# A second GELU pass on ACT in place of a rounding copy on DVE, in a fused adaLN block on Trainium2

## Chip, cores and metric

The kernel runs on one core of one Trainium2 chip. The metric is the device time of one execution in microseconds; the median of the runs shown counts. One more execution was taken with the hardware profiler, and all rows below come from its trace.

## The reference

One layer works on `x` of shape 4 x 2048 x 256 (batches, tokens, channels). A small product gives six vectors of 256 channels for each batch (`sa, ca, ga, sb, cb, gb`). Cut to what matters here:

```python
h = _layernorm(x) * (1 + ca) + sa
# inside the first half:
h2 = _s4d(_layernorm(h, norm1), ...)          # a causal convolution over tokens, per channel
u  = h + h2
g  = _layernorm(u) * norm2_w + norm2_b
g  = gelu(g @ fc1_w.T + fc1_b, approximate=False)   # 256 -> 1024
x  = x + ga * (u + g @ fc2_w.T + fc2_b)             # 1024 -> 256
# second half:
h = _layernorm(x) * (1 + cb) + sb
x = x + gb * tanh(h @ weight @ aux_weight1 @ aux_weight2 + bias)
```

All tensors are float32. The change is in what lies between the two products of the MLP, the one to 1024 hidden channels (fc1) and the one back to 256 (fc2).

## The kernel before

The tokens are cut into 16 groups of 128 tokens of all 4 batches, 512 tokens each (`G = 16`, `B = 4`). A first stage computes the modulation, the first normalization and the scan of the convolution, a second one the convolution by channel, and the **main loop** does the MLP and the second half. Only the main loop is touched.

The main loop is a software pipeline: step `i` does the MLP of group `i`, the second half of group `i-1` up to its product, and the last operations (bias, tanh, gate, output) of group `i-2`, and prepares the normalized input of group `i+1`. It runs for `i` = -1 to 17 with the first and last steps written out and steps 2 to 13 in a hardware loop. `live(k)` says that a group `k` exists. Each engine has its own program, in an order written out by hand, and the programs meet at semaphores: a producer counts one up, a consumer waits for a value.

Precision is kept by splitting: a float32 tile is taken as a rounded high part (type `fp32r`, with the suffix `_hi`) and a remainder (`_lo`), and a product is the sum of three, hi x hi, hi x lo and lo x hi.

The hidden layer of a group has eight blocks (`MB = 8`) of 128 hidden channels by 512 tokens. For block `m`:

- PE, `fc1(m)` (line 1132 on; its matmuls are recorded as line 1004, a helper): six matmuls of 512 columns into one of two PSUM banks, `f1[:, m % 2]`. It waits until the gelu of block `m-2` is done (`gelu_done`), since that one frees the bank.
- ACT, `gelu(m)` (line 649, its activation is line 653): waits for `fc1_mm`, and for `hid_split` of block `m-2`, which frees one of the two buffers of `gel`; then one activation from PSUM with the bias column into `gel[:, m % 2]`, and counts `gelu_done`.
- DVE, `split_hidden(m)` (line 915): waits for `gelu_done`, and for `fc2_mm` of block `m-4`, which frees one of the four places of the ring `hid_hi`, `hid_lo` (`HID_RING = 4`); then a copy that rounds, `gel` to `hid_hi` (line 920, CAST in the rows), a wait for it, and a subtraction `hid_lo = gel - hid_hi` (line 922, recorded as line 896, the helper `low_part`), which counts `hid_split`.
- PE, `fc2(m)` (line 1143, matmuls at line 1151): waits for `hid_split`, then twelve matmuls of 256 columns, four batches by three products, summed over `m` in `acc`; counts `fc2_mm`.

PE's order in a step, from line 1156: fc1 of blocks 0 to 3, fc2(0), fc1(4), fc2(1), fc1(5), fc2(2), transposes of group `i-1` (`zf`, line 1129), fc1(6), fc2(3), fc1(7), fc2(4), transposes of group `i+1` (`zn`), fc2(5), fc2(6), fc2(7), and the product of the second half for group `i-1`, 24 matmuls with `wf_hi`, `wf_lo`.

ACT's order, from line 662: gelu(0), tanh of group `i-2` (line 667), gelu(1) to gelu(3), the normalization `zf` (line 577), gelu(4), gelu(5), the normalization `zn`, gelu(6), the columns `fT` (line 658) of the first half of the channels, gelu(7), `fT` of the second half, `gT` (line 707).

DVE's order, from line 940: the sums `s1` (lines 946, 948), the bias for the tanh (line 930), split of block 0, statistics of group `i-1`, split of 1, the output sum (line 937), split of 2, statistics of group `i+1`, split of 3, splits of 4 to 7, then the split of `fT` into `f_hi`, `f_lo` and of `gT` into `g_hi`, `g_lo`. POOL does additions and a product of whole groups (lines 527, 534, 547) and the reciprocal roots (line 508).

Of the kernel before, what the change touches and what calls it, by code (L numbers as in the profile page):

```python
# [23 lines left out]
ACT = mybir.ActivationFunctionType  # L24
# [7 lines left out]
HID_RING = 4  # L32
# [4 lines left out]
def adaln_block(nc, x, log_tau, log_dt, mix, D, n1w, n1b, n2w, n2b, fc1_w, fc1_b, fc2_w, fc2_b,  # L37
# [6 lines left out]
    MB = HID // P  # L44
# [12 lines left out]
    with ExitStack() as ctx:  # L57
        def tile(stack, name, shape, dt=F32, side="left"):
            return stack.enter_context(nc.sbuf_tensor(name, shape, dt, side=side))

        def sem(name):
            return ctx.enter_context(nc.semaphore(name))
# [11 lines left out]
        fc1b_c = tile(ctx, "fc1b_c", [P, MB])  # L74
# [79 lines left out]
        gel = tile(ctx, "gel", [P, 2, BANK])  # L154
        hid_hi = tile(ctx, "hid_hi", [P, HID_RING, BANK], F32R)
# [3 lines left out]
        acc, f1, tr, fo = (ps[:, 2 * i:2 * i + 2, :] for i in range(4))  # L159
# [46 lines left out]

        zn_done, zn_tr, gT_done, g_split = sem("zn_done"), sem("zn_tr"), sem("gT_done"), sem("g_split")
        fc1_mm, gelu_done, hid_split, fc2_mm = sem("fc1_mm"), sem("gelu_done"), sem("hid_split"), sem("fc2_mm")
        g_hi_done, hid_hi_done, f_hi_done = sem("g_hi_done"), sem("hid_hi_done"), sem("f_hi_done")
        s1_done, s2_done, xg_done, x2_done = sem("s1_done"), sem("s2_done"), sem("xg_done"), sem("x2_done")  # L210
        zf_done, zf_tr, fT_done, f_split, f_mm = sem("zf_done"), sem("zf_tr"), sem("fT_done"), sem("f_split"), sem("f_mm")
        fb_done, tanh_done, gated, out_done = sem("fb_done"), sem("tanh_done"), sem("gated"), sem("out_done")
# [1 line left out]
        def live(k):  # L214

            return not isinstance(k, int) or 0 <= k < G

        def after(k):

            return not isinstance(k, int) or k >= 0  # L220
# [19 lines left out]
        def pieces(k):  # L240


            return enumerate([slice(0, B // 2), slice(B // 2, B)] if isinstance(k, int) and k == G - 1 else [slice(0, B)])

        def latest(i):

            return isinstance(i, int) and i == G

        def tb_of(k):

            return zn if isinstance(k, int) and k == G - 1 else tb
# [7 lines left out]
        def group(t, k):  # L259

            return t[:, k, :, :] if isinstance(k, int) else t[:, bass.ds(k, 1), :, :].rearrange("p o b c -> p (o b) c")
# [14 lines left out]
        def zfT_block(group_, k, b):  # L276

            if isinstance(group_, int) and group_ == G - 1:
                piece, place = b // (B // 2), k * (B // 2) + b % (B // 2)
                return tr[:, piece, place * P:(place + 1) * P]  # L280
            return fo[:, k, b * P:(b + 1) * P]
# [270 lines left out]
        def _(act):  # L552
# [20 lines left out]
            def normed(out_of, in_of, which, par, done, bs=slice(0, B)):  # L573

                for b in range(bs.start, bs.stop):
                    last = act.activation(out_of[:, b, :], in_of[:, b, :], ACT.Identity,  # L576
                                          bias=nmr[:, par, which, b:b + 1], scale=rstd[:, par, which, b:b + 1])
                last.then_inc(done, 1)
# [39 lines left out]
            for g in range(G):  # L618
                last = act.activation(f_all[top, g, :], f_first[:, :], ACT.Identity,
                                      bias=gk[:, 1, g:g + 1], scale=decay[top, 2, g:g + 1])  # L620
# [27 lines left out]
            def main(i, par):  # L648
                def gelu(m):
                    act.wait_ge(fc1_mm, i * MB + m + 1)  # L650
                    if m >= 2 or after(i - 1):
                        act.wait_ge(hid_split, i * MB + m - 1)
                    act.activation(gel[:, m % 2, :], f1[:, m % 2, :], ACT.Gelu, bias=fc1b_c[:, m:m + 1]).then_inc(gelu_done, 1)  # L653

                def channel_modulated(k, bs=slice(0, B)):

                    for b in range(bs.start, bs.stop):
                        last = act.activation(fT[:, k, b * P:(b + 1) * P], zfT_block(i - 1, k, b), ACT.Identity,
                                              bias=sb_c[:, k, b:b + 1], scale=cb_c[:, k, b:b + 1])
                    last.then_inc(fT_done, 1)  # L660

                if live(i):
                    gelu(0)
                def tanh():
                    for p, bs in pieces(i - 2):
                        act.wait_ge(fb_done, i - 1 + p)
                        act.activation(tb_of(i - 2)[:, bs, :], tb_of(i - 2)[:, bs, :], ACT.Tanh).then_inc(tanh_done, 1)

                if live(i - 2) and not latest(i):
                    tanh()  # L670
                if live(i):
                    for m in range(1, 4):
                        gelu(m)
                if live(i - 1):
                    for p, bs in pieces(i - 1):
                        act.wait_ge(nmr_done[1], i + p)
                        normed(zf, xr[:, 1 - par, :, :], 1, 1 - par, zf_done, bs)
                if live(i):
                    gelu(4)
                    gelu(5)  # L680
                if live(i + 1):
                    act.wait_ge(nmr_done[0], i + 2)
                    normed(zn, group(h, i + 1), 0, 1 - par, zn_done)
                if live(i):
                    gelu(6)
                if live(i - 1):
                    act.wait_ge(zf_tr, i)
                    if isinstance(i, int) and i == 1:
                        act.wait_ge(mod_columns_in, 16 * 2 * KB)
                if live(i):  # L690
                    if live(i - 1):
                        channel_modulated(0)
                    gelu(7)
                    if live(i - 1):
                        channel_modulated(1)
                elif live(i - 1):
                    for p, bs in pieces(i - 1):
                        act.wait_ge(zf_tr, i + p)
                        channel_modulated(0, bs)
                        channel_modulated(1, bs)  # L700
                    tanh()
                if live(i + 1):
                    act.wait_ge(zn_tr, i + 2)
                    if isinstance(i, int) and i == -1:
                        act.wait_ge(columns_in, 64)
                    for k in range(KB):
                        last = act.activation(gT[:, k, :], tr[:, k, :], ACT.Identity,
                                              bias=n2b_c[:, k:k + 1], scale=n2w_c[:, k:k + 1])
                    last.then_inc(gT_done, 1)
# [4 lines left out]
        def _(v):  # L714
# [180 lines left out]
            def low_part(lo, whole, hi, done):  # L895
                v.tensor_tensor(lo, whole, hi.bitcast(F32), ALU.subtract).then_inc(done, 1)  # L896
# [17 lines left out]
            def main(i, par):  # L914
                def split_hidden(m):
                    ring = m % HID_RING
                    v.wait_ge(gelu_done, i * MB + m + 1)
                    if m >= HID_RING or after(i - 1):
                        v.wait_ge(fc2_mm, i * MB + m + 1 - HID_RING)
                    v.tensor_copy(hid_hi[:, ring, :], gel[:, m % 2, :]).then_inc(hid_hi_done, 1)  # L920
                    v.wait_ge(hid_hi_done, i * MB + m + 1)
                    low_part(hid_lo[:, ring, :], gel[:, m % 2, :], hid_hi[:, ring, :], hid_split)

                def biased():
# [26 lines left out]
                if live(i):  # L951
                    split_hidden(0)
# [4 lines left out]
                if live(i):  # L957
                    split_hidden(1)
# [8 lines left out]
                if live(i):  # L967
                    split_hidden(2)
# [250 lines left out]
```

## Time and profile before

| | us |
|---|---|
| median of 3 runs | 726.94 |
| lowest and highest run | 726.21, 729.24 |
| span of the profiled execution, first to last instruction | 726.1 |

The profiled execution's time is its span; what lies around the span is not listed apart, and the span is within 0.2% of the median.

How to read the rows: PE is TensorE's matmuls, PEld its weight loads, which overlap them; DVE is VectorE, ACT ScalarE, POOL GpSimd. Times are microseconds from the start of the span, or durations, unless marked ns. A name such as `gel<-ps` is what an instruction writes and reads; `x128` a count. The ends of matmuls are modelled, so durations of neighbouring matmuls overlap and the spacing of their starts is the better measure. The granted clock (PEclk) is a share of TensorE's full speed: 1.00 is 2.4 GHz and 0.50 is 1.2 GHz.

### The profile page before, as it was taken

The numbers are of one execution on the slowest core, as the hardware profiler recorded it, in microseconds if no ns is written. First come the engines' busy times: TensorE is split into PE (matmuls) and PEld (weight loads), VectorE is DVE, ScalarE is ACT, GpSimd is POOL, SyncE is SP. The second block draws the span as 40 slices with busy tenths as digits, with TensorE's granted clock in tenths as the row PEclk, the third lists the DMA queues.
The fourth block names the chain that finished last, engine by engine and source line by source line (L and its number), as shares of the span: only waits on it lengthen the run. The fifth ranks groups of instructions, "written<-read, shape, count | busy, mean of one in ns | idle before, by whom it ended". The sixth has DMA issues, their size and how long they took to land.

```text
span 726.1 us, 12220 instructions
## 1 busy us (share of the span) xinstructions
PE 621.3 (86%) x4331; PEld 546.2 (75%) x4331; DVE 581.7 (80%) x1085; ACT 333.6 (46%) x618; POOL 309.1 (43%) x185
## 2 busy tenths in 40 slices
PE   4565555757799849999999999999999999999984
PEld 0453444545688848898998998999999999999973
DVE  3689999999534336789899899889889889889864
ACT  0746555556001023356456346346346446456423
POOL 3456666663245631125324334334334334334333
PEclk9567887687989968999999999999999999999996
DMA  7639930000356420001011011011011011012101
GB/s 214 178 92 248 253 76 0 0 0 0 79 143 161 130 74 1 1 1 59 6 53 58 16 42 58 20 38 58 24 34 58 27 31 58 29 30 59 31 28 59
DMA packets 58167, 45.81 MB, mean 63 GB/s; under 512 B 24205, under 2 KB 55570, under 8 KB 58138
## 3 DMA queue, kind: packets, MB, share of 16 engines
q1 hardware_dynamic: 56778, 45.41, 22.2%
q8 instruction: 19, 0.31, 0.2%
q10 hardware_dynamic: 1360, 0.01, 0.1%
q14 instruction: 10, 0.08, 0.0%
HBM read 32.79 MB, written 12.61 MB: 63 GB/s over the span
## 4 chain that ended last, share of the span: by engine, by line
PE 66%; DVE 18%; DMA 6%; issue 5%; POOL 2%; ACT 1%; DVEq 1%; SPq 1%; ACTq 0%; POOLq 0%
PE ps L1004 36%; PE ps L1151 25%; DVE bn L731 6%; PE ps L1129 4%; DMA toep<-toep_d 3%; DVE nmr L765 3%; DVE mv L721 2%; DMA h<-in_L_attn_x_dram 1%; DVE h L761 1%; DVE ym L771 1%; DMA mod_d<-modr 1%; POOL rstd L493 1%; DMA sa_t<-mod_d 1%; DVEq L731 1%; DVE mv L725 0%
## 5 line engine op out<-in xcount | busy, mean ns | idle before, releaser
L653 ACT ACTIVATE gel<-ps,fc1b_c 128x512 f32<-128x512 f32 x128 | 87.7, 686 | 194.9 <-PE ps L1004 127.0
L1151 PE MATMUL ps<-fc_hi,hid_hi 128*128 128x256 f32 x512 | 145.5, 284 | 0.2
L1151 PE MATMUL ps<-fc_lo,hid_hi 128*128 128x256 f32 x512 | 144.2, 282 | 0.0
L1151 PE MATMUL ps<-fc_hi,hid_lo 128*128 128x256 f32 x512 | 143.2, 280 | 0.0
L527 POOL TENSOR_TENSOR xr<-s,xr 128x1024 f32<-128x1024 f32 (+1 forms) x17 | 38.7, 2276 | 171.5 <-DVE s L948 171.5
L1004 PE MATMUL ps<-g_hi,fc_hi 128*128 128x512 f32 x256 | 103.3, 404 | 3.5 <-DVE g_lo L896 3.5
L920 DVE CAST hid_hi<-gel 128x512 fp32r<-128x512 f32 x128 | 81.8, 639 | 27.5 <-ACT gel L653 27.0
L1004 PE MATMUL ps<-g_hi,fc_lo 128*128 128x512 f32 x256 | 101.5, 396 | 0.0
L1004 PE MATMUL ps<-g_lo,fc_hi 128*128 128x512 f32 x256 | 101.4, 396 | 0.0
L1151 PEld LDWEIGHTS ps<-fc_hi,hid_hi 128*128 128x128 f32 x512 | 96.3, 188 | 4.6 <-DVE hid_lo L896 1.1
L1151 PEld LDWEIGHTS ps<-fc_lo,hid_hi 128*128 128x128 f32 x512 | 96.3, 188 | 3.4
L1151 PEld LDWEIGHTS ps<-fc_hi,hid_lo 128*128 128x128 f32 x512 | 96.6, 189 | 0.0
L896 DVE TENSOR_TENSOR hid_lo<-gel,hid_hi 128x512 fp32r<-128x512 f32 x128 | 92.9, 726 | 4.4
L1004 PE MATMUL ps<-ym,e_y 128*128 128x256 f32 x128 | 50.1, 559 | 46.1 <-DVE ym L771 46.1
L1004 PEld LDWEIGHTS ps<-ym,e_y 128*128 128x128 f32 x128 | 33.7, 275 | 58.8 <-DVE ym L771 30.8
L508 POOL TENSOR_TENSOR rstd<-ve,mhalf 128x4 f32<-128x4 f32 (+1 forms) x33 | 38.8, 1175 | 91.0 <-DVE ve L727 91.0
L731 DVE BATCH_NORM_STATS2 bn<-h 128x6 f32 (+1 forms) x192 | 65.9, 408 | 10.3 <-POOL h L499 5.3
L1004 PE MATMUL ps<-zh,toep 64*64 64x64 f32 x1024 | 59.6, 285 | 8.4 <-DMA toep<-toep_d 8.4
L1004 PEld LDWEIGHTS ps<-zh,toep 64*64 64x64 f32 x1024 | 56.5, 157 | 11.3 <-issue 6.5
L576 ACT ACTIVATE z<-h,nmr,rstd 128x256 f32 (+1 forms) x64 | 33.2, 589 | 58.8 <-DVE nmr L765 58.7
L518 POOL TENSOR_TENSOR h<-h,p_tab 128x512 f32<-128x512 f32 (+2 forms) x33 | 40.3, 1225 | 45.6 <-DVE h L908 45.6
L1004 PEld LDWEIGHTS ps<-g_hi,fc_hi 128*128 128x128 f32 x256 | 48.6, 190 | 11.8 <-DVE g_lo L896 3.9
(134 smaller groups left out, 1261.2 us busy)
## 6 DMA issues: line engine op xcount, KB each, us to landing
h<-in_L_attn_x_dram SPq DMA_DIRECT2D x16, 512.0 KB, 5.7
toep<-toep_d SPq DMA_DIRECT2D x32, 256.0 KB, 4.1
xr<-in_L_attn_x_dram SPq DMA_DIRECT2D x16, 512.0 KB, 4.4
out_dram<-tb SPq DMA_DIRECT2D x15, 512.0 KB, 3.2
toep_d<-kpad SPq DMA_DIRECT2D x2, 2048.0 KB, 12.2
w_raw<-in_L_attn_fc_w_dram SPq DMA_DIRECT2D x8, 256.0 KB, 4.1
wm<-in_L_wmod_dram SPq DMA_DIRECT2D x1, 1024.0 KB, 8.3
wm<-in_L_wmod_dram SPq DMA_DIRECT2D x1, 512.0 KB, 4.0
```

What stands on the lines that cost most here:

```text
L508: pool.tensor_tensor(rstd[:, par, which, bs], ve[:, which, bs], mhalf[:, which, bs], ALU.pow) \
L518: pool.tensor_tensor(hc, hc, pc, ALU.add).then_inc(p_added, 1)
L527: pool.tensor_tensor(xr[:, 1 - par, bs, :], s1[:, bs, :], xr[:, 1 - par, bs, :], ALU.add).then_inc(x2_done, 1)
L576: last = act.activation(out_of[:, b, :], in_of[:, b, :], ACT.Identity, bias=nmr[:, par, which, b:b + 1], scale=rstd[:, par, which, b:b + 1])
L653: act.activation(gel[:, m % 2, :], f1[:, m % 2, :], ACT.Gelu, bias=fc1b_c[:, m:m + 1]).then_inc(gelu_done, 1)
L731: last = v.bn_stats(bn[:, which, b, :], src[:, b, :])
L765: v.scalar_tensor_tensor(nmr[:, par, kinds(t), :], mv[:, 0, kinds(t), :], -0.5, rstd[:, par, kinds(t), :], ALU.mult, ALU.mult).then_inc(nm ...
L896: v.tensor_tensor(lo, whole, hi.bitcast(F32), ALU.subtract).then_inc(done, 1)
L920: v.tensor_copy(hid_hi[:, ring, :], gel[:, m % 2, :]).then_inc(hid_hi_done, 1)
L1004: return pe.matmul(o, lhs, rhs, start=start, stop=stop)
L1129: last = pe.transpose(dst(k, b), src[:, b, k * P:(k + 1) * P], ident[:, :])
L1151: last = pe.matmul(by_batch(acc)[:, b, :], g[:, ring, b * P:(b + 1) * P], w[:, m, :], start=m == 0 and n == 0 and b % 2 == 0, stop=m == MB ...
```

## The change

ACT evaluates gelu twice from the same PSUM bank: first into `hid_hi` (rounded on the write, type `fp32r`), then into the float32 tile `gel` as before, and counts `gelu_done` after the second. DVE's rounding copy and the wait behind it go; its subtraction stays. ACT now waits for the ring's place itself (`fc2_mm`); DVE keeps its own wait for it.

```diff
-        g_hi_done, hid_hi_done, f_hi_done = sem("g_hi_done"), sem("hid_hi_done"), sem("f_hi_done")
+        g_hi_done, f_hi_done = sem("g_hi_done"), sem("f_hi_done")
...
                     act.wait_ge(fc1_mm, i * MB + m + 1)
                     if m >= 2 or after(i - 1):
                         act.wait_ge(hid_split, i * MB + m - 1)
+                    if m >= HID_RING or after(i - 1):
+                        act.wait_ge(fc2_mm, i * MB + m + 1 - HID_RING)
+                    act.activation(hid_hi[:, m % HID_RING, :], f1[:, m % 2, :], ACT.Gelu, bias=fc1b_c[:, m:m + 1])
                     act.activation(gel[:, m % 2, :], f1[:, m % 2, :], ACT.Gelu, bias=fc1b_c[:, m:m + 1]).then_inc(gelu_done, 1)
...
                     v.wait_ge(gelu_done, i * MB + m + 1)
                     if m >= HID_RING or after(i - 1):
                         v.wait_ge(fc2_mm, i * MB + m + 1 - HID_RING)
-                    v.tensor_copy(hid_hi[:, ring, :], gel[:, m % 2, :]).then_inc(hid_hi_done, 1)
-                    v.wait_ge(hid_hi_done, i * MB + m + 1)
                     low_part(hid_lo[:, ring, :], gel[:, m % 2, :], hid_hi[:, ring, :], hid_split)
```

## Rows read from the trace of the kernel before

**Rows 1.** The page, busy us, share of the span and instructions.
```profile
PE 621.3 (86%) x4331; PEld 546.2 (75%) x4331; DVE 581.7 (80%) x1085; ACT 333.6 (46%) x618; POOL 309.1 (43%) x185
```

**Rows 2.** Window of iterations 2 to 15: us; busy PE, PEld, DVE, ACT, POOL; clock, DMA, GB/s.
```profile
325.15:704.90 379.75, 379.44 (x2572) 348.96 (x2570) 335.89 (x607) 198.20 (x372) 142.34 (x70) 1.00 0.13 39
```

**Rows 3.** Waits from 323 to 700 us (total, times, longest): first, fourth, fifth, last line.
```profile
POOL xr L527 <- DVE s L948: 147.6, 14, 12.5
...
ACT gel L653 <- DVE hid_lo L896: 60.2, 28, 3.0
DVE hid_hi L920 <- ACT gel L653: 18.4, 18, 2.3
...
ACT gT L707 <- PE ps L1129: 0.2, 1, 0.2
```

**Rows 4.** Groups by line: busy us, mean ns; the cast whole span, the others 300 to 700.
```profile
L920 DVE CAST hid_hi<-gel 128x512 fp32r<-128x512 f32 x128 | 81.8, 639 | 27.5 <-ACT gel L653 27.0
...
L653 ACT ACTIVATE gel<-ps,fc1b_c 128x512 f32<-128x512 f32 x119 | 81.5, 685 | 177.9 <-PE ps L1004 110.1 <-DVE hid_lo L896 66.2
```

**Rows 5.** Timeline of PE and its weight loads, start of iteration 9: start, duration.
```profile
516.53 0.40 PE L1004 MATMUL ps<-g_hi,fc_lo 128*128 128x512 f32 x1
518.16 0.39 PE L1004 MATMUL ps<-g_hi,fc_hi 128*128 128x512 f32 x1
...
517.93 0.19 PEld L1004 LDWEIGHTS ps<-g_hi,fc_hi 128*128 128x128 f32 x1
...
519.33 0.19 PEld L1004 LDWEIGHTS ps<-g_hi,fc_hi 128*128 128x128 f32 x1
```

**Rows 6.** Timeline of ACT, the same stretch.
```profile
517.04 0.69 ACT L653 ACTIVATE gel<-ps,fc1b_c 128x512 f32<-128x512 f32 x1 [7.15 <-PE ps L1004]
517.62 1.05 ACT L667 ACTIVATE tb<-tb 128x1024 f32<-128x1024 f32 x1
518.57 0.68 ACT L653 ACTIVATE gel<-ps,fc1b_c 128x512 f32<-128x512 f32 x1
```

**Rows 7.** Timeline of DVE, the same iteration.
```profile
517.85 0.43 DVE L920 CAST hid_hi<-gel 128x512 fp32r<-128x512 f32 x1 [0.99 <-ACT gel L653]
518.31 0.69 DVE L896 TENSOR_TENSOR hid_lo<-gel,hid_hi 128x512 fp32r<-128x512 f32 x1
...
529.91 2.63 DVE L920 CAST hid_hi<-gel 128x512 fp32r<-128x512 f32 x1
```

**Rows 8.** Timeline of DVE, PE and its weight loads in iteration 1.
```profile
300.61 2.78 DVE L896 TENSOR_TENSOR hid_lo<-gel,hid_hi 128x512 fp32r<-128x512 f32 x1
...
303.44 0.19 PEld L1151 LDWEIGHTS ps<-fc_hi,hid_hi 128*128 128x128 f32 x1 [0.57 <-DVE hid_lo L896]
...
303.67 0.28 PE L1151 MATMUL ps<-fc_lo,hid_hi 128*128 128x256 f32 x1
```

**Rows 9.** Timeline of DVE and PE at the end of an iteration.
```profile
509.08 1.23 DVE L896 TENSOR_TENSOR f_lo<-fT,f_hi 128x1024 fp32r<-128x1024 f32 x1
...
510.95 1.23 DVE L896 TENSOR_TENSOR g_lo<-gT,g_hi 128x1024 fp32r<-128x1024 f32 x1
...
512.50 0.28 PE L1004 MATMUL ps<-wf_hi,f_hi 128*128 128x256 f32 x1
...
515.36 0.39 PE L1004 MATMUL ps<-g_hi,fc_hi 128*128 128x512 f32 x1
```

**Rows 10.** PE busy by window around stops: us, busy (count), PEclk, DMA share, GB/s.
```profile
213.00:214.00 1.00, 0.29 (x5) 1.00 0.64 109
...
243.30:244.50 1.20, 0.07 (x2) 1.00 0.02 7
244.50:247.00 2.50, 2.50 (x47) 0.68 0.80 210
247.00:249.00 2.00, 2.00 (x40) 0.54 0.00 0
...
300.12:303.44 3.32, 3.19 (x14) 1.00 0.01 2
```

## Prediction

> **What bounds the kernel now.** I read the busy shares first: PE is busy 86% of the span, DVE 80%, ACT 46% [rows 1]. An average like that mixes a start-up, a convolution and a main loop, so the second view is the main loop alone, from group 2 to the last hidden block: in 379.75 us PE is busy for 379.44, at a granted clock of 1.00 [rows 2]. There is no time in which PE stands still, so nothing that another engine does faster can shorten this stretch. The third view is the list of waits in the main loop [rows 3]: its 13 lines name ACT, DVE and POOL as those that wait, and PE in none. DVE is as busy as 88% of this stretch (335.89 of 379.75), but it works in PE's shadow. A full iteration repeats every 27.13 us. So the question is only whether the change makes PE wait, and where its margins are thinnest.
>
> The thinnest place is the start of an iteration. PE issues four fc1 blocks in a row there, each six matmuls in 1.40 us (the last one of block 0 starts at 516.53, the first one of block 2 at 518.16) [rows 5]. There are two PSUM banks for them, so block 2 waits for gelu(0) and block 3 for gelu(1). The first weight load of block 2 is at 517.93 and that of block 3 at 519.33 [rows 5]. On ACT, gelu(0) runs from 517.04 to 517.73, the tanh of group i-2 starts at 517.62, and gelu(1) runs from 518.57 to 519.25 [rows 6]. The margins are 0.20 us for block 2 and 0.08 us for block 3. The second one is hardly more than the time that a released PE needs to start.
>
> **The change part by part.** *DVE loses the cast.* It is 639 ns on average over 128 [rows 4]; most take 0.43, as the one at 517.85, and some stand behind POOL, as the one at 529.91 with 2.63 us [rows 7]. Total 81.8 us of DVE time. I price this at nothing in the 14 iterations from group 2 on, since PE covers all DVE work there [rows 2, 3]. Who waited for the cast was the subtraction behind it, and who waits for that is fc2 on PE and the next but one gelu on ACT.
>
> *ACT gains 128 activations.* The duration of one is 685 ns on average [rows 4]; the pitch is what counts on a busy engine, and that is 0.58 us (gelu(0) at 517.04, tanh at 517.62) [rows 6]. The row that prices a second pass without an overlap is the 0.69 duration itself; I take 0.58, since the rows of ACT that follow each other without a new wait all show it, and keep 0.69 for the range. ACT goes from 198 to some 263 us of 380 (112 more at 0.58) [rows 2]: still not full. But the order within ACT is fixed, and gelu_done now comes one pass later.
>
> The Trainium skill's page "ScalarE: Activation LUTs", section "What ACT_TABLE_LOAD costs", gives an activation with a bias column as 280 ns and 0.833 ns per element, with an overlap of 93 ns between neighbours, hence 0.71 us and a pitch of 0.61; the trace has 0.69 and 0.58, and with the page's pitch the time below would be about 1 us longer.
>
> *One more wait on ACT, for fc2_mm.* gelu(m) now waits for fc2(m-4), which PE issues ahead of fc1(m); so it is over when fc1(m) is. It can only cost its own handling. ACT starts gelu(0) 0.11 us after the last matmul of block 0 ends (516.53 plus 0.40) [rows 5, 6] with two waits to handle, so a third costs between 0 and 0.11; I take 0.05, and only at gelu(0), where ACT is idle before. The wait for the ring on DVE stays where it is and is already over.
>
> *The sum for one iteration.* gelu(0): first pass 517.04 + 0.05 = 517.09, second pass 517.67, ends 518.36. The release to PE takes 0.05 us: a subtraction that ends at 303.39 (300.61 plus 2.78) lets a weight load start at 303.44 [rows 8]. Block 2 loads at 518.41 in place of 517.93. That is a first delay of some 0.35, which the next one swallows: tanh 518.25, first pass of gelu(1) at 519.20 (tanh's pitch is 0.95, from 517.62 to 518.57), second pass 519.78, end 520.46, block 3 loads at 520.51 in place of 519.33: 1.18 late. A little comes back, as a weight load that normally waits a full slot behind the running matmul is at once followed by its own: after a stop the second matmul comes 0.23 after the load (303.44, 303.67), which is some 0.11 for the load and 0.12 for a slot of 256 columns [rows 8]; for 512 columns, whose slot is 0.23, that makes 0.34 where undisturbed it is 0.47, two slots. So PE loses 1.18 - 0.13 = 1.05 us.
>
> *Is it made up later?* No: PE has no other idle time to give back. Does it hurt more than once per iteration? At blocks 4 to 7 an fc2 block lies between two fc1 blocks, and PE takes 2.8 us for a pair against 1.16 of ACT. DVE's first subtraction starts when gelu(0) is through, at 518.48, against 518.31 before [rows 7], and the ones behind it come no later, seen from PE, which is itself 1.05 later. At the end of the iteration ACT has two second passes between the blocks 6 and 7 and the columns of fT and gT, which puts f_lo and g_lo some 1.5 us later, against PE's own 1.05: about 0.5 net. Before, f_lo ends at 510.31 and g_lo at 512.18 [rows 9]; PE's matmuls on f start at 512.50 and the first on the new g at 515.36, so both keep over 1.5 us.
>
> *The sum.* The tanh of group i-2 runs in iterations 2 to 15: 14 x 1.05 = 14.7. Iteration 0 has no tanh; PE starts it at half clock, and I put its loss at 0.2. In iteration 1 PE waits today for two subtractions; the first is held up by 2.78 us [rows 8] and will be so again, the second comes a cast (0.43) earlier, which gives PE back about 0.3. Start and tail hold no hidden block. Sum: +14.6. The profiled execution has a span of 726.1, and the runs have a median of 726.94, 0.1% away; I add to the median: 741.5.
>
> *Bounds.* Low: no cost for the third wait makes 1.00 x 14 = 14.0, with 0.5 for the early iterations either way 740. High: two passes that do not overlap (2 x 0.11) and a third wait of 0.11 make 1.33 x 14 = 18.6, 746.
>
> **The rivals.** (a) *Faster or no change: DVE's relief decides.* Place: DVE and POOL in the main loop. The cast at 529.91 shows DVE held for 2.2 us by POOL, and without casts this happens less. The Trainium skill's page "SBUF — State Buffer" tells it as a port pair that DVE and GpSimd take in turn, the loser blocked for the whole instruction; the 2.63 row agrees. For this to shorten the kernel PE would have to be waiting for DVE, which it does in iteration 1 only; price, both waits there gone: -0.9, so 726. It decides only if gelu(1)'s second pass ends before about 519.4, that is if two added passes cost ACT less than 0.2 us in place of 1.16. No row speaks for that. Chance 5%, most of it for no change.
>
> (b) *The clock falls.* PE now stands still for about 1 us in each iteration. In the trace a stop of 0.7 us at 213 leaves the clock at 1.00, and so do the two stops in iteration 1; after the stop at 243.3, 1.2 us, the next 2.5 us have 0.68 and the 2 us behind them 0.54 [rows 10], that is mostly the lower of the two levels (1.2 GHz), some 3.4 us of it. That was with the small 64x64 matmuls of the convolution. If the main loop lost its clock like this, 3.4 us at half speed would cost 1.7 more in each of 14 iterations: 765. Against it: the matmuls here use the whole array, and one stop in 28 us. Chance 6%.
>
> (c) *The subtraction takes the cast's place behind POOL.* It reads two SBUF tiles, and in iteration 1 it was held for 2.78 us [rows 8]. If this hits the subtractions of blocks 4 to 7, gT and fT slip, and f_lo eats its 1.6 us of slack. Up to 1 us in each iteration: 755. Chance 6%. Against it: POOL's long operation there comes after a transfer, and a block is late by 2.2 us already today at 529.91 without PE noticing.
>
> **How the numbers follow.** The forecast, PE held by gelu(1) once per iteration, has 83% and reaches from 740 to 746. Range 738 to 748: the bounds with 2 us to each side for the spread of the runs (726.21 to 729.24); it leaves out (a), (b), (c) and little else. 0.5% is 3.6 us, about what a measurement of this kernel can tell from no change. Slower by more than that: the forecast, (b), (c), 95%. Within: 4%. Faster: 1%.
>
> **What would show it.** In the profile after, ACT should show 256 gelu activations, in pairs 0.58 apart; DVE some 80 us less; and the waits of the main loop a new line, PE for ACT's gelu, at the blocks 2 and 3 of fc1, some 10 to 15 us in all. The period should be 28.2 in place of 27.13 us, and the clock 1.00. A period still at 27.1 would show the step wrong in which gelu(1) holds block 3; one above 28.6 with a lower clock is (b); PE waiting for f_lo or hid_lo is (c).

## The result and the profile after

The changed kernel takes 743.62 us in the median of 4 runs (741.44 to 744.16), beside 727.34 us for the kernel before in the same series (726.21 to 729.24): a ratio of 1.0215 with a 95% interval of 1.0189 to 1.0241. It is slower by 16.3 us; the forecast was slower by 14.6. The profiled execution has a span of 742.4 us, again 16.3 over the one of before.

The busy shares of the page after, to be read beside [rows 1]:

```profile
PE 629.2 (85%) x4331; PEld 544.4 (73%) x4331; DVE 511.9 (69%) x957; ACT 404.6 (55%) x746; POOL 314.0 (42%) x185
```

DVE gives up 70 us and 128 instructions, ACT takes on 71 us and 128. Both stay well under full. If shares decided, the kernel would be the same or better. What decides is the list of waits in the main loop, 323 to 720 us (total, times, longest), to be read beside [rows 3]:

```profile
ACT hid_hi L655 <- PE ps L1005: 127.9, 55, 7.0
DVE hid_lo L899 <- ACT gel L656: 87.5, 44, 3.0
...
PEld ps L1005 <- ACT gel L656: 19.6, 28, 0.9
...
PE ps L1005 <- ACT gel L656: 6.3, 14, 0.4
...
PEld ps L1005 <- DVE f_lo L899: 0.7, 1, 0.7
PE ps L1005 <- DVE f_lo L899: 0.5, 1, 0.5
```

PE stood in no line of this list before. Now its weight loads wait for gelu 28 times, that is twice in each of 14 iterations, and the last two lines name DVE's `f_lo`, once each: that is the end of iteration 1, at 323.91 us. DVE, with its work gone, waits for ACT.

Where the two stops are is seen in the timeline of an iteration of the hardware loop, the one that has fc1's block 0 at 524.37 (start, duration): ACT, weight loads and matmuls of PE, to be read beside [rows 5, 6].

```profile
526.12 0.69 ACT L655 ACTIVATE hid_hi<-ps,fc1b_c 128x512 fp32r<-128x512 f32 x1 [6.97 <-PE ps L1005]
526.71 0.68 ACT L656 ACTIVATE gel<-ps,fc1b_c 128x512 f32<-128x512 f32 x1
527.27 1.06 ACT L670 ACTIVATE tb<-tb 128x1024 f32<-128x1024 f32 x1
528.22 0.69 ACT L655 ACTIVATE hid_hi<-ps,fc1b_c 128x512 fp32r<-128x512 f32 x1
528.79 0.69 ACT L656 ACTIVATE gel<-ps,fc1b_c 128x512 f32<-128x512 f32 x1
...
527.44 0.19 PEld L1005 LDWEIGHTS ps<-g_hi,fc_hi 128*128 128x128 f32 x1 [0.55 <-ACT gel L656]
...
529.54 0.19 PEld L1005 LDWEIGHTS ps<-g_hi,fc_hi 128*128 128x128 f32 x1 [0.87 <-ACT gel L656]
...
524.37 0.39 PE L1005 MATMUL ps<-g_hi,fc_hi 128*128 128x512 f32 x1
...
525.53 0.40 PE L1005 MATMUL ps<-g_hi,fc_lo 128*128 128x512 f32 x1
...
529.54 0.50 PE L1005 MATMUL ps<-g_hi,fc_hi 128*128 128x512 f32 x1 [0.45 <-ACT gel L656]
529.88 0.39 PE L1005 MATMUL ps<-g_lo,fc_hi 128*128 128x512 f32 x1
```

The reader should follow one chain: second pass of gelu(0) ends at 527.39, block 2 loads at 527.44; tanh; second pass of gelu(1) ends at 529.48, block 3 loads at 529.54. Block 3 loads 5.17 us after block 0's first matmul, where it was 3.97 before [rows 5, 9], so 1.20 late, and the short restart (0.34 from the first to the second matmul) gives 0.13 back. The period of the hardware loop, from the first matmul of one iteration to that of the next, went from 27.13 to 28.21 us: 1.08 more. PE's busy time in a stretch of this loop, which was without a gap before [rows 2], and its clock (us, busy, clock, DMA share, GB/s):

```profile
355.00:665.00 310.00, 303.89 (x2024) 1.00 0.12 37
```

**Where the 16.3 us lie.** First matmul of fc1 in iteration 0: 272.39 us in both traces. From there to iteration 1, 25.17 before and 26.22 after: 1.05 more. Iteration 1, 27.87 and 28.27: 0.40 more. From iteration 2 to the end, 400.67 and 415.52: 14.85 more, which is 14 times 1.08 less a little in the two iterations outside the hardware loop and the tail. The first of these three parts is not the change's, as the last section shows; the other two, 15.25 together, are.

### The profile page after: what moved, and what is told of

The parts are those of the page before. It is cut to its first block, busy times and chain, and to the rows that moved or that the text cites. A ratio compares the mean times of both kernels' runs of the same rounds, so it can differ in the third digit from the quotient of the medians.

```text
span 742.4 us, 12244 instructions
## 1 busy us (share of the span) xinstructions
PE 629.2 (85%) x4331; PEld 544.4 (73%) x4331; DVE 511.9 (69%) x957; ACT 404.6 (55%) x746; POOL 314.0 (42%) x185
## 4 chain that ended last, share of the span: by engine, by line
PE 58%; DVE 18%; issue 7%; ACT 6%; DMA 6%; POOL 2%; DVEq 1%; SPq 1%; ACTq 0%; POOLq 0%
PE ps L1005 31%; PE ps L1152 23%; DVE bn L734 6%; PE ps L1130 4%; DMA toep<-toep_d 3%; ACT gel L656 3%; DVE nmr L768 2%; DVE mv L724 2%; DVE hid_lo L899 2%; ACT hid_hi L655 1%; DMA h<-in_L_attn_x_dram 1%; DVE h L764 1%; DVE ym L774 1%; ACT fT L661 1%; DMA mod_d<-modr 1%
## 5 line engine op out<-in xcount | busy, mean ns | idle before, releaser
L655 ACT ACTIVATE hid_hi<-ps,fc1b_c 128x512 fp32r<-128x512 f32 x128 | 88.3, 690 | 148.8 <-PE ps L1005 141.9
L899 DVE TENSOR_TENSOR hid_lo<-gel,hid_hi 128x512 fp32r<-128x512 f32 x128 | 96.4, 763 | 103.4 <-ACT gel L656 103.0
L1005 PE MATMUL ps<-g_hi,fc_hi 128*128 128x512 f32 x256 | 106.8, 417 | 11.1 <-ACT gel L656 6.3
L508 POOL TENSOR_TENSOR rstd<-ve,mhalf 128x4 f32<-128x4 f32 (+1 forms) x33 | 46.8, 1418 | 76.2 <-DVE ve L730 76.2
```

The lines of the kernel that those rows point to most:

```text
L508: pool.tensor_tensor(rstd[:, par, which, bs], ve[:, which, bs], mhalf[:, which, bs], ALU.pow) \
L655: act.activation(hid_hi[:, m % HID_RING, :], f1[:, m % 2, :], ACT.Gelu, bias=fc1b_c[:, m:m + 1])
L1005: return pe.matmul(o, lhs, rhs, start=start, stop=stop)
```

## The experiments

All were timed against the kernel before on the same chip. The first two are edits of the kernel before, the others of the changed kernel.

**Blocks 2 to 7 only.** The second pass stays in six of eight blocks; blocks 0 and 1 go back to the copy on DVE.

```diff
+                    if m >= 2:
                         ... wait for fc2_mm, pass into hid_hi ...
...
-                    v.tensor_copy(hid_hi[:, ring, :], gel[:, m % 2, :]).then_inc(hid_hi_done, 1)
-                    v.wait_ge(hid_hi_done, i * MB + m + 1)
+                    if not (m >= 2):
+                        v.tensor_copy(hid_hi[:, ring, :], gel[:, m % 2, :]).then_inc(hid_hi_done, 1)
+                        v.wait_ge(hid_hi_done, i * 2 + m + 1)
```

> Blocks 0 and 1 of each group as in the kernel before (one gelu, rounding copy on DVE), blocks 2 to 7 with the second gelu pass on ACT: 96 of the 128 extra passes stay. Theory (PE is held only at blocks 2 and 3 of fc1, by gelu(0) and gelu(1)): no stop is left, 727 to 729 us, period 27.1 us. Rival (ACT's extra work costs wherever it stands, or fT and gT come too late): three quarters of the loss stay, some 739 us.

Measured: 730.3 us beside 727.58, ratio 1.0038 (1.0023 to 1.0052). Three quarters of the extra passes stay and five sixths of the loss are gone. Between 355 and 665 us (us, busy, clock, DMA share, GB/s) PE stands still for nothing:

```profile
355.00:665.00 310.00, 310.00 (x2088) 1.00 0.13 39
```

The period is back at 27.13. The 2.7 us that remain are more than the theory gave (727 to 729 us). The weight loads of PE show where some 2 us of them are, once, in iteration 2, which takes 29.01 us, and not in the loop's steady state:

```profile
332.75 0.19 PEld L1156 LDWEIGHTS ps<-fc_hi,hid_hi 128*128 128x128 f32 x1 [1.60 <-DVE hid_lo L900]
336.00 0.19 PEld L1156 LDWEIGHTS ps<-fc_hi,hid_hi 128*128 128x128 f32 x1 [0.58 <-DVE hid_lo L900]
```

DVE enters that iteration late, behind the end of iteration 1, and its subtraction, from 329.94 on, overlaps a long operation of POOL (329.58 to 332.16) and takes 2.76 in place of 0.69. In this trace the pairs do have a price away from blocks 0 and 1, but only where the pipeline has not yet settled.

**Blocks 0 and 1 only.** The same edit with `m < 2`: a quarter of the passes.

> The other half: the second gelu pass only in blocks 0 and 1, blocks 2 to 7 with the copy on DVE; 32 of the 128 extra passes. Theory: the whole loss, 742 to 744 us, period 28.2 us. Rival (cost spread over the passes): a quarter of it, some 731 us.

Measured: 742.6 us, ratio 1.0199 (1.0185 to 1.0214). Weight loads wait 28 times for gelu, 19.6 us, and the period is 28.21, as in the changed kernel. A quarter of the added work makes nearly the whole loss. With the run before, the place is settled.

**Tanh later.** ACT's order alone: gelu(0), gelu(1), tanh.

```diff
+                if live(i):
+                    gelu(1)
                 if live(i - 2) and not latest(i):
                     tanh()
                 if live(i):
-                    for m in range(1, 4):
+                    for m in range(2, 4):
                         gelu(m)
```

> All pairs as changed, but ACT does the tanh of group i-2 behind gelu(1) in place of ahead of it. Theory (the chain gelu(0) twice, tanh, gelu(1) twice sets block 3): without the 0.95 us of tanh in it block 2 is held 0.5 and block 3 0.5 at its weight load, about 0.4 us of PE in each of 14 iterations, so 733 to 735 us. Rival (two passes hold the bank too long whatever stands between, or tanh then holds up DVE and fc2): no gain, 743 us or more.

Measured: 735.03 us, ratio 1.0107 (1.0091 to 1.0123); period 27.60, so 0.47 in place of 1.08 are lost per iteration. Over half of the loss is the one tanh that stands between the two pairs, with all 128 extra passes still there. The time is at the upper end of what was expected, but the rest of the loss is made otherwise: block 2's weight load waits 0.55 for gelu(0), block 3's hardly waits, and that of fc2(1) waits 0.25 for DVE's `hid_lo`, as it did in none of the settled iterations before. DVE's statistics ahead of that subtraction now overlap POOL's product behind the later tanh: one of its small operations takes 2.25, where the longest of them takes 1.27 in the changed kernel.

**One pass, no copy.** ACT writes only the rounded tile, DVE subtracts the tile from itself, so the low part of the hidden layer is zero and left out.

```diff
-                    act.activation(hid_hi[:, m % HID_RING, :], f1[:, m % 2, :], ACT.Gelu, ...)
-                    act.activation(gel[:, m % 2, :], f1[:, m % 2, :], ACT.Gelu, ...).then_inc(gelu_done, 1)
+                    act.activation(hid_hi[:, m % HID_RING, :], f1[:, m % 2, :], ACT.Gelu, ...).then_inc(gelu_done, 1)
...
-                    low_part(hid_lo[:, ring, :], gel[:, m % 2, :], hid_hi[:, ring, :], hid_split)
+                    low_part(hid_lo[:, ring, :], hid_hi[:, ring, :].bitcast(F32), hid_hi[:, ring, :], hid_split)
```

> DVE's relief alone: ACT makes one pass, into the rounded tile, DVE makes no copy and subtracts the tile from itself; the remainder of the hidden layer is left out of the result (it is zero). Theory (PE never waits for DVE from iteration 2 on): 726 to 728 us, at most 0.9 us gained in iteration 1. Rival (DVE's copies, and their contention with POOL, cost time in the kernel before): clearly faster, below 724 us.

Measured: 726.95 us in 12 runs beside 727.58, ratio 0.9986 (0.9977 to 0.9995). DVE's copies, gone without any price on ACT, are worth 0.6 us of 727. The trace has them in iteration 1, which takes 27.23 us in place of 27.87; the period stays at 27.13. Rival (a) of the prediction has no ground: from iteration 2 on PE does not wait for DVE.

**No third wait.** ACT's wait for `fc2_mm` is left out, being covered by the one for `fc1_mm`.

> The changed kernel without ACT's wait for fc2_mm, which the wait for fc1_mm covers, as PE issues fc2(m-4) ahead of fc1(m). In the profile after, ACT starts gelu(0) 0.19 us after the last matmul of block 0 in the hardware loop, where it was 0.11 before. Theory (the third wait costs 0.08 on the chain in each of the 12 iterations of the hardware loop): 1 us less than the changed kernel, period 28.13 us. Rival (the wait is handled while ACT waits anyway): no difference, period 28.21.

It ran beside the changed kernel once more.

> The changed kernel itself, unaltered, as the measure for the next two on the same chip: 742 to 745 us.

Measured: 741.53 us (ratio 1.0200, 1.0186 to 1.0214), the changed kernel 743.4 (1.0219, 1.0205 to 1.0233). The period is 28.14, 0.07 less, which is 0.9 us over the twelve iterations of the loop; the rest of the 1.9 lies ahead of it or in the spread (the two intervals overlap). So the wait's price in the loop is as the theory had it, and the total by itself would not show it surely. The traces show it in the hardware loop alone: there ACT starts gelu(0) 0.18 to 0.19 us after the last matmul of block 0 with three waits and 0.11 to 0.12 with two, but in iterations 1, 14 and 15, which are written out, 0.03 to 0.04 with either.

**A third pass in block 1, and in block 5.** One more gelu pass, into the ring's place of `hid_lo`, which DVE overwrites later.

```diff
+                    if m == 1:
+                        act.activation(hid_lo[:, m % HID_RING, :], f1[:, m % 2, :], ACT.Gelu, bias=fc1b_c[:, m:m + 1])
```

> The changed kernel with one more gelu pass in block 1 only, behind the one into the high part, into the ring place of the low part, which DVE overwrites later. Theory (block 3 of fc1 is held by the end of gelu(1)): 0.58 us more in each of 14 iterations and some in the first two, 8 to 9 us over the changed kernel, 751 to 753 us, at a clock of 1.00 in the main loop. Rival (ACT is busy two thirds of the main loop and takes one more pass of eight blocks into its idle time): no more than 744. Rival (the clock falls when PE stops longer): over 760.

> The same extra pass in block 5 in place of block 1. Theory (blocks 4 to 7 have an fc2 block between two fc1 blocks, and ACT has time there): the period stays at 28.21 us and the time at 742 to 745. Rival (one more pass costs the same wherever it stands, or pushes fT and gT past their slack): 751 us.

Measured: 751.52 us (ratio 1.0308, 1.0287 to 1.0328) with the pass in block 1, 742.54 (1.0185, 1.0165 to 1.0204) with it in block 5. The periods are 28.77 and 28.21: the same instruction costs its full pitch, 0.56, in one place and nothing in the other. The stop at block 3 with the third pass, from the weight loads of the first of the two kernels, and its window from 355 to 665 us:

```profile
534.69 0.19 PEld L1007 LDWEIGHTS ps<-g_hi,fc_hi 128*128 128x128 f32 x1 [1.45 <-ACT gel L658]
```

```profile
355.00:665.00 310.00, 297.74 (x1971) 1.00 0.12 37
```

PE is busy for 6 us less of this window than in the changed kernel, and the granted clock is still 1.00.

## Why the prediction was right, step by step, and where not

*PE is full, so only a wait of PE can move the time.* Shown from both sides: DVE's relief alone gives 0.6 us, and the placed passes cost exactly where PE waits for them. Two of the signs were sized badly: DVE gave up 70 us where I wrote 80, as the subtractions grew from 92.9 to 96.4 us and the small `mv` operations from 31.2 to 35.7; and the waits of the weight loads for gelu are 19.6 us where I wrote 10 to 15 (0.55 at block 2 and 0.87 at block 3 in the iteration above).

*gelu(1) holds block 3, once per iteration.* Shown by the two halves, by the tanh and by the third pass. Forecast 1.05 us for an iteration, measured 1.08. Within that, the load of block 3 came 1.20 late against 1.18, and the restart gave 0.13 as worked out.

*The pitch of the added passes.* 526.12 to 526.71 is 0.59, 528.22 to 528.79 is 0.57, as the rows of before had it, also with the rounded type as output. The pitch of 0.61, an estimate from the duration and the overlap that the Trainium skill's page "ScalarE: Activation LUTs" gives, section "What ACT_TABLE_LOAD costs", is the larger; the trace decides.

*The third wait.* Put at 0.05, between 0 and 0.11. ACT starts gelu(0) 0.19 after the last matmul of block 0 ends (525.53 plus 0.40), 0.08 more than before; without the wait the period falls by 0.07. Mis-sized by 0.03 in each iteration of the hardware loop, 0.4 us in all.

*Iterations 0 and 1.* This step failed. I gave +0.2 and -0.3; the traces have +1.05 and +0.40, together 1.5 more than forecast, which is nearly the whole difference between 14.6 and 16.3. For iteration 0 it is the clock and not the change: see the last section. Iteration 1 is the change's, and both traces of the changed kernel have 28.27 us for it. The second subtraction does come earlier there, as I wrote, and PE's wait for it is gone, but the iteration ends late. The timeline of DVE and PE there:

```profile
312.31 2.35 DVE L895 SCALAR_TENSOR_TENSOR nmr<-mv,rstd 128x4 f32<-128x4 f32 x1 [0.90 <-POOL rstd L508]
...
321.90 0.69 DVE L985 CAST f_hi<-fT 128x1024 fp32r<-128x1024 f32 x1 [0.70 <-ACT fT L661]
322.63 1.23 DVE L899 TENSOR_TENSOR f_lo<-fT,f_hi 128x1024 fp32r<-128x1024 f32 x1
...
323.91 0.19 PEld L1005 LDWEIGHTS ps<-wf_hi,f_hi 128*128 128x128 f32 x1 [0.72 <-DVE f_lo L899]
```

The same in the kernel before:

```profile
311.24 2.34 DVE L892 SCALAR_TENSOR_TENSOR nmr<-mv,rstd 128x4 f32<-128x4 f32 x1 [0.17 <-POOL rstd L508]
...
320.39 1.23 DVE L896 TENSOR_TENSOR f_lo<-fT,f_hi 128x1024 fp32r<-128x1024 f32 x1
...
322.44 0.19 PEld L1004 LDWEIGHTS ps<-wf_hi,f_hi 128*128 128x128 f32 x1
```

A small DVE operation is held up beside POOL in both kernels (2.35 and 2.34 us), and ACT's `zn` waits for it. From the iteration's first matmul (298.61, and 297.56 before) `zn` starts at 16.08 and 16.06, so nothing is later up to there. What is new are the two added passes of gelu(6) and gelu(7) between `zn` and `fT`: `f_lo` ends at 25.25 in place of 24.06, 1.19 later. Before, PE loaded for `f` 0.82 after that end; now it waits 0.72 for it. In the run with pairs in blocks 0 and 1 only, the small operation is held as long (2.36), PE does not wait for `f_lo`, and the iteration takes 27.49. I had reckoned the slack of `f_lo` from a settled iteration only. It is rival (c)'s result, `fT` late, by the added passes and not by a held subtraction, once and by a smaller stop than its price.

*Rival (b), the clock.* The windows of the main loop have 1.00 in the changed kernel and also with weight loads that wait 1.45 us. It did not happen.

*Relief for DVE priced at nothing in the settled loop.* Right; the start is where it is worth something, 0.6 us in all.

*What is luck in the number.* The 1.05 us of iteration 0 are in this pair of traces and not the change's, so the traces give the change 15.25 us, 0.65 from the forecast. How much of the same spread is in the difference of the two medians, 16.3, is not shown.

## What to carry to other kernels

When one engine is full, look up which of its waits has the thinnest margin, and price an edit on another engine there: here it was 0.20 and 0.08 us at two of eight blocks, and the same pass cost its whole pitch in block 1 and nothing in block 5. Moving work from a busier engine to a less busy one lengthened the time that a PSUM bank is held, and that is what PE waits for. An in-order engine's neighbours count too: over half of the loss was an unrelated tanh queued between the two pairs.

## What the runs showed of the hardware that was not expected

**The clock's rise moves by 2 us.** At the start of the main loop PE comes out of a stop at 0.50 and rises later. PE's windows in the kernel before, in the changed kernel, and in the one with a single pass (us, busy, clock, DMA share, GB/s):

```profile
276.00:278.00 2.00, 2.00 (x10) 0.97 0.00 0
278.00:280.00 2.00, 2.00 (x11) 1.00 0.00 0
```

```profile
276.00:278.00 2.00, 2.00 (x6) 0.50 0.00 0
278.00:280.00 2.00, 2.00 (x9) 0.89 0.00 0
```

```profile
276.00:278.00 2.00, 2.00 (x7) 0.50 0.00 0
278.00:280.00 2.00, 2.00 (x9) 0.90 0.00 0
```

The kernel with a single pass has no stop at blocks 2 and 3 and yet 26.23 us for iteration 0, as the changed kernel's 26.22; the second profile of the changed kernel has 25.14, as the kernel before with its 25.17. The traces fall on both sides or between, whatever the edit: pairs in blocks 0 and 1 only 26.21, pairs in blocks 2 to 7 25.87, the third pass in block 5 25.07. So about 1 us of the difference between two single traces is this and nothing that the edit did.

**A small operation of POOL ends a fixed time after the DVE instruction beside it.** POOL's root of four columns went from a median of 1216 to 1484 ns with nothing changed in it. POOL and DVE in the kernel before, and in the changed kernel:

```profile
521.92 1.25 POOL L508 TENSOR_TENSOR rstd<-ve,mhalf 128x4 f32<-128x4 f32 x1 [0.64 <-DVE ve L727]
...
521.86 0.43 DVE L920 CAST hid_hi<-gel 128x512 fp32r<-128x512 f32 x1
522.32 0.69 DVE L896 TENSOR_TENSOR hid_lo<-gel,hid_hi 128x512 fp32r<-128x512 f32 x1
```

```profile
531.45 1.51 POOL L508 TENSOR_TENSOR rstd<-ve,mhalf 128x4 f32<-128x4 f32 x1 [0.64 <-DVE ve L730]
...
531.39 0.69 DVE L899 TENSOR_TENSOR hid_lo<-gel,hid_hi 128x512 fp32r<-128x512 f32 x1
```

It ends 0.88 us after the copy's end before (523.17, 522.29) and 0.88 after the subtraction's end now (532.96, 532.08). The copy's 0.43 against 0.69 is the 0.27 by which the root grew. The Trainium skill's page "SBUF — State Buffer", section "Who interferes with whom", says that a DVE instruction with two SBUF inputs contends with a GpSimd instruction that reads SBUF, and that the order of issue decides who blocks. The trace agrees, with POOL the one that waits beside the subtraction, which starts 0.06 earlier, and DVE the one in iteration 1 (2.35 us), where POOL's product starts 0.06 earlier (312.25). But the subtraction behind the copy, at 522.32, takes its usual 0.69 while the root is still running, so the root does not hold DVE up until its recorded end. All this is off the path in the settled loop, where DVE's `nmr` waits 0.90 for the root and PE for neither.
